# Attention and binary convolution on one core: four more places for z in the last stage, outputs of resident images first

### What does this kernel compute?

```python
# layer 0
g_x = conv1x1(xf, Wg, bg).transpose(0, 2, 1)
theta_x = conv1x1(xf, Wth, bth).transpose(0, 2, 1)
phi_x = conv1x1(xf, Wph, bph)
f = jnp.einsum('bnc,bcm->bnm', theta_x, phi_x)
y = jnp.einsum('bnm,bmc->bnc', softmax(f), g_x).transpose(0, 2, 1)
wy = conv1x1(y, Ww, bw)
z = (wy - mean) * rsqrt(var + EPS) * gamma + beta + x   # mean, var over batch and points
# layer 1
a = sign(z)
y = conv3x3(a, alpha * sign(weights))                   # 256 -> 256 channels, padding 1
out = (y - mu) * rsqrt(var + EPS) * gamma + beta + z    # mu, var over batch and points
```

### What was edited?

Four more images get a place of their own for z in the last stage: in the two plane buffers (`v_inner`, `v_outer`), in the convolution weights (`wu`) and in the projection weights, for which `wproj` and `ww16` become one tile `w16` of 4 KB per partition. Three of these places are free when the last convolution has read them, the fourth (which also holds `m_first`) when VectorE has added it. The ring then serves 8 images instead of 12, so each of its slots is filled once for the last stage and no load is issued in that stage. The outputs' order changes from an alternation of ring and resident images to: the 20 resident images, the four new places, the eight of the ring.

```diff
-LATE_Y, LATE_X = 3, 17
+LATE_Y, LATE_X, LATE_P = 3, 17, 4
 SLOTS = 8
-RINGED = B - LATE_Y - LATE_X
+RINGED = B - LATE_Y - LATE_X - LATE_P
...
-        wproj = sb("wproj", [P, 3, KT, 2, IC], fp16)
-        ww16 = sb("ww16", [P, 2, C], fp16)
+        w16 = sb("w16", [P, 2 * N], fp16)
+        wproj = w16[:, 0:3 * KT * 2 * IC].rearrange("p (a k b i) -> p a k b i", a=3, k=KT, b=2)
+        ww16 = w16[:, 3 * KT * 2 * IC:2 * N].rearrange("p (b i) -> p b i", b=2)
...
+        late_p = (v_inner.ap().rearrange("p s a r j -> p (s a r j)").bitcast(fp32)[:, 0:N],
+                  v_outer.ap().rearrange("p s r q j -> p (s r q j)").bitcast(fp32)[:, 0:N],
+                  wu.ap().rearrange("p k d a o -> p (k d a o)").bitcast(fp32)[:, 0:N],
+                  w16.ap().bitcast(fp32))
...
         ring_images = list(range(B - RINGED, B))
-        resident = list(range(LATE_Y)) + list(range(B - RINGED - 1, LATE_Y - 1, -1))
+        planes_place = list(range(LATE_Y + LATE_X, LATE_Y + LATE_X + LATE_P))
+        resident = list(range(LATE_Y)) + list(range(LATE_Y + LATE_X - 1, LATE_Y - 1, -1))
         pieces = [(resident[0], slice(0, HALF)), (resident[0], slice(HALF, N))]
-        pieces += [(b, slice(0, N)) for b in ring_images[0:4] + [
-            b for two in zip(resident[1:], ring_images[4:]) for b in two] + resident[1 + RINGED - 4:]]
+        pieces += [(b, slice(0, N)) for b in resident[1:] + planes_place + ring_images]
...
+            def load_late_p(i):
+
+                if i == LATE_P - 1:
+                    eng.wait_ge(partial_ready[1], B)
+                else:
+                    eng.wait_ge(conv_done[1], PLANES * B - (2 if i == 0 else 0))
+                eng.dma_start(late_p[i], z_dram[planes_place[i], 1]).then_inc(late_p_loaded[i], 16)
...
                 if half == 0:
                     for i, b in enumerate(range(B - 1, -1, -1)):
+                        if i == B - 1:
+                            load_late_p(0)
                         eng.wait_ge(out_ready, i + 1)
                         eng.dma_start(out_v[b, 0], z_slot[i % SLOTS]).then_inc(out_stored[i % SLOTS], 16)
                         if i >= 2:
                             refill(i - 2)
...
+                    load_late_p(1)
+                    load_late_p(2)
                     refill(B - 2)
+                    load_late_p(3)
                     refill(B - 1)
                 else:
                     for i, (b, cols) in enumerate(pieces):
...
-                        if i >= 4 and pieces[i - 2][0] in ring_images[0:RINGED - SLOTS]:
-                            refill(B + ring_images.index(pieces[i - 2][0]))
```

More of the change, by code:

```diff
@@ L217, in build @@
         sb("gap4", [P, 2048], u8)
-        m_first = wproj.ap().rearrange("p a k b i -> p (a k b i)").bitcast(fp32)[:, 0:HALF]
+        m_first = w16.ap().bitcast(fp32)[:, 0:HALF]
         sb("gap3", [P, 1024], u8)
@@ L282, in build @@
         late_loaded, late_x_loaded = sem("late_loaded"), [sem(f"late_x_loaded{i}") for i in range(LATE_X)]
+        late_p_loaded = [sem(f"late_p_loaded{i}") for i in range(LATE_P)]
         scaled_ready, out_ready = sem("scaled_ready"), sem("out_ready")
@@ L344, in tail_z @@
                 return z_slot[ring_images.index(b) % SLOTS]
+            if b in planes_place:
+                return late_p[planes_place.index(b)]
             return late_y[:, b] if b < LATE_Y else late_x[:, b - LATE_Y]
@@ L1058, in turn_out @@
                         eng.wait_ge(z_loaded[k % SLOTS], slot_loads(k % SLOTS, B // SLOTS + k // SLOTS))
+                    elif b in planes_place:
+                        eng.wait_ge(late_p_loaded[planes_place.index(b)], 16)
                     elif b < LATE_Y:
```

### Where does the old version spend its time?

One profiled execution on the slowest core, in us unless ns is written; L12 is line 12 of the kernel. 1 busy time (PEld: TensorE's weight loads), 2 busy tenths in 40 slices (PEclk: granted clock), 3 DMA queues, 4 the chain that ended last, 5 costly groups with the idle time before them and its releaser, 6 DMA issues. The chain is left out here.

```text
span 1468.5 us, 30554 instructions
## 1 busy us (share of the span) xinstructions
PE 1381.7 (94%) x9164; PEld 828.0 (56%) x9164; DVE 1321.4 (90%) x2198; ACT 1181.7 (80%) x1758; POOL 430.9 (29%) x394
## 2 busy tenths in 40 slices
PE   6999999999999999999999999989999999999940
PEld 3666666666666666666666666664444444444420
DVE  5989899999999999999999999978888888999996
ACT  5898888888888888888888877856777777788886
POOL 4544345434543444344434444210000000000000
PEclk9999999999999999999999999999999999999975
DMA  6989888899888888998889899979999998777789
GB/s 194 206 196 228 212 218 200 221 212 220 204 214 213 218 205 214 213 223 202 214 214 223 206 217 232 229 169 327 329 332 323 331 322 295 257 250 264 265 295 405
DMA packets 654231, 356.52 MB, mean 243 GB/s; under 512 B 603504, under 2 KB 604400, under 8 KB 653936
## 3 DMA queue, kind: packets, MB, share of 16 engines
q1 hardware_dynamic: 654192, 356.05, 88.8%
HBM read 121.64 MB, written 83.89 MB: 140 GB/s over the span
## 5 line engine op out<-in xcount | busy, mean ns | idle before, releaser
L1167 PE MATMUL psum<-tp 128*128 128x512 f16 x1536 | 374.0, 379 | 4.7 <-POOL tp L509 4.7
L816 DVE SCALAR_TENSOR_TENSOR p<-p,rden 128x1024 bf16<-128x1024 f32 x255 | 359.7, 1410 | 3.4 <-ACT p L579 2.8
L812 DVE TENSOR_SCALAR_CACHE_REDUCE p<-psum 128x1024 f32<-128x1024 f32 x256 | 312.1, 1219 | 52.5 <-PE psum L1167 48.9
L579 ACT ACTIVATE p<-p,rden 128x1024 f16<-128x1024 f32 x256 | 294.0, 1148 | 73.2 <-DVE rden L795 71.6
L607 ACT ACTIVATE p<-psum,shift 128x1024 f32<-128x1024 f32 x256 | 285.0, 1113 | 73.8 <-DVE p L812 73.1
L1078 PE MATMUL psum<-pT,g 128*128 128x256 f16 x1024 | 279.9, 273 | 5.5 <-ACT y L588 2.4
L1080 PE MATMUL psum<-pT,g 128*128 128x256 f16 x1024 | 279.9, 273 | 0.0
L1079 PE MATMUL psum<-pT,g 128*128 128x256 bf16 x1024 | 279.8, 273 | 0.0
L1167 PEld LDWEIGHTS psum<-tp 128*128 128x128 f16 x1536 | 147.5, 98 | 163.7 <-POOL tp L509 4.9
L525 POOL TENSOR_TENSOR y<-y 128x256 f16<-128x256 f32 x127 | 96.7, 762 | 437.3 <-DVE y L758 437.3
L517 POOL TENSOR_TENSOR x<-x 128x512 bf16<-128x512 f32 x126 | 186.9, 1484 | 24.7 <-ACT x L603 24.7
(11 more groups left out here) (152 smaller groups left out, 2323.5 us busy)
## 6 DMA issues: line engine op xcount, KB each, us to landing
xb<-x SPq DMA_DIRECT2D x32, 1024.0 KB, 8.4
z_scratch<-zb SPq DMA_DIRECT2D x32, 1024.0 KB, 10.3
x<-x SPq DMA_DIRECT2D x31, 1024.0 KB, 5.9
y_scratch<-y SPq DMA_DIRECT2D x32, 512.0 KB, 3.0
yb<-y_scratch SPq DMA_DIRECT2D x32, 512.0 KB, 5.4
xb<-z_scratch SPq DMA_DIRECT2D x22, 512.0 KB, 4.8
out<-zb SPq DMA_DIRECT2D x22, 512.0 KB, 3.0
out<-xb SPq DMA_DIRECT2D x22, 512.0 KB, 3.0
```

What stands on the lines that cost most here:

```text
L579: eng.activation(p16[:, nt % RING, 0], p32[:, nt % 2], ACT.Copy, scale=rden[:, nt % 2:nt % 2 + 1]).then_inc(phi_ready, 1)
L812: eng.tensor_scalar(p32[:, t % 2], S[t % 2].rearrange("p a n -> p (a n)"), -SCORE_F, None, ALU.mult, ALU.min, accum_out=shift[:, t % 2:t % ...
L816: eng.scalar_tensor_tensor(p16_lo[:, nt % RING], p32[:, nt % 2], rden[:, nt % 2:nt % 2 + 1], p16[:, nt % RING, 0], op0=ALU.mult, op1=ALU.s ...
L1167: last = eng.matmul(S[t % 2][:, h], tp16[:, par, 0, stat, rows], tp16[:, par, 1, mov, h * HALF:(h + 1) * HALF], start=(stat == 0 and mov = ...
```

### How fast was the old version?

| | before |
|---|---|
| median of 3 runs | 1470.36 us |
| time of the profiled execution | 1470.29 us |
| its span | 1468.5 us |
| TensorE (PE) busy | 1381.7 us, 94% |
| VectorE (DVE) busy | 1321.4 us, 90% |
| ScalarE (ACT) busy | 1181.7 us, 80% |
| mean DMA rate | 243 GB/s |
| first scaling of the last stage | 1417.44 us |

### Faster or slower?

About level: a run takes 0.15% less time than it did.

The changed kernel takes 1469.03 us (median; 1467.15 to 1472.06) where the kernel before takes 1470.88 us (1468.58 to 1472.36) beside it: a ratio of 0.9985, 95% interval 0.9979 to 0.9991. That is 2.2 us less, with 1.3 and 3.1 us as the ends of the interval, and inside the 0.2% that counts as no difference.

What follows compares the result with a forecast made beforehand. The prediction took the last stage as bound by transfers; 2.7 us of idle DMA time plus 0.2 to 0.3 us is filled by moved loads, so 1470.36 - 3.0 gives 1467.3 us, range 1465.6 to 1469.0.

Steps and rivals of the forecast that it cites:

- its second case: Last stage: the moved loads fill the idle DMA time only partly, near 1468.3 us, within 0.2%; chance of same 0.42.
- The order costs nothing: Outputs of the last stage: one image costs VectorE 1.2 us wherever it lies; ring images come last, long after their loads.
- Bound by transfers, with about 8 us of slack of VectorE and ScalarE: Last stage: DMA engines are behind, share 1.03 at 420 GB/s until close to the end; VectorE and ScalarE have slack.
- The term that was mis-sized: Before the first outputs: four moved loads, needing 6.5 us, fill all idle DMA time, 2.7 us plus 0.2 to 0.3 us.
- four windows: Idle DMA time in 1408 to 1410, 1412 to 1414, 1418 to 1420, 1420 to 1422: 0.44, 0.78, 0.88, 0.64 us.
- The rival of a slowdown: Six loads bunched at 1413 us delay the first outputs, eat the gain, add 3 us: 1473.4 us; chance of slower 0.04.

### Why was the prediction right, and where its sum was off?

The prediction read the last stage as bound by transfers, said that the change removes no bytes, and so priced it by the DMA time that lay idle before the first outputs: 3.0 us, 1467.3 us in all, with 1465.6 to 1469.0 as range. The kernel takes 1469.03 us beside 1470.88 us before, a ratio of 0.9985 (0.9979 to 0.9991), which is 2.2 us (1.3 to 3.1). Against the 1470.36 us from which the prediction started, that is 1468.2 us. The direction was right, and so was the mechanism in the main. The size was not: the most weight lay on a gain just over 0.2%, and the measured 0.15% is just under, where the prediction had put its second case, a partial fill of the idle time with 1468.3 us.

**Main cause.** The gain comes from four loads of 512 KB that used to be issued among the outputs of the last stage and now fill idle DMA time ahead of the first of them. In a stretch of 21.8 us that opens 9.2 us before the first scaling of the last stage, the 16 DMA engines had a busy share of 0.87 before and 0.99 after, where full engines show 1.03: 3.4 us of idle time became 0.8 us, with the same 22.2 MB from the start of the stretch to the end of the span. The controlled run is the changed kernel with only those four loads issued in the last stage again: its share in that stretch is 0.85, and from its first scaling to its end it takes 51.06 us, the length of the kernel before, where the changed kernel takes 48.75 and 49.68 us in two profiles. The whole of that run came to 0.9995 (0.9986 to 1.0004) of the kernel before. The whole times alone do not separate it from the changed kernel, whose two sets of runs came to 0.9985 and 0.9993; the length of the last stage does.

**"The order costs nothing."** Right. With the early loads and the old alternation of ring and resident images the kernel took 0.9984 (0.9974 to 0.9993) of the time before, and 47.97 us for the last stage. Fewer refills behind stores bring nothing by themselves either: the run with the loads put back had none and gained nothing in the last stage.

**"Bound by transfers, with about 8 us of slack of VectorE and ScalarE."** The bound was right. With the four loads left out altogether (four images then lack their z) the last stage took 44.97 us, 3.8 us less than the changed kernel's 48.75 us and 4.7 us less than its 49.68 us, at the same work of the computing engines; the whole came to 0.9958 (0.9942 to 0.9973). The 8 us hold as an estimate: before the change the span ends 11.3 us after the last shift is done (1457.2 us), and a store of 512 KB out of `zb` took 3.0 us from issue to landing in the median. With the four loads left out the last shift is done at 1460.2 us and the span ends at 1465.4 us, 5.2 us later, which leaves about 2 us of slack by the same sum.

On the rate, the last stage moves data at 420 GB/s from 1433 to 1463 us before the change, with a program on one core only. The Trainium skill, HBM Reference, Specifications (TRN2), gives about 358 GB/s as one core's share of its HBM and says that a core streaming alone measures near 425 GB/s. This case agrees with the second figure; with the first, an estimate for the 22.2 MB from the start of the stretch on is 62 us, where 60.3 us before and 58.0 us after were measured.

**The term that was mis-sized.** The prediction took the filled idle time as gained in full. The time from the start of the stretch to the end of the span can be taken apart by the shares (idle time is length x (1.03 - share) / 1.03; all in us). The last column is not a part of the sum; it says how far apart the 16 parts of the last store landed, from the first to the last of the 16 increments that its semaphore received, as the trace holds them:

| | idle in the first 21.8 us | idle in the last 5 us | the rest | sum | last store lands over |
|---|---|---|---|---|---|
| before | 3.4 | 1.3 | 55.6 | 60.3 | 0.9 |
| after, first profile | 0.8 | 2.3 | 54.9 | 58.0 | 2.0 |
| after, second profile | 1.1 | 3.2 | 54.6 | 58.9 | 2.9 |
| new places and order, loads late | 3.8 | 1.3 | 55.2 | 60.3 | 0.6 |
| early loads, old order | 1.1 | 1.7 | 54.4 | 57.2 | 1.4 |
| two loads early, two late | 1.3 | 1.8 | 55.8 | 58.9 | 1.7 |

The early idle time shrank by 2.6 and 2.3 us. The forecast had counted 3.0 us of it in four windows and said that the loads would fill all; 3.4 us lay there, and 0.8 and 1.1 us stayed. The term that it lacked is the second column: 1.0 and 1.9 us are given back at the very end. There the mean share does not fall from 1.03 to 0 at once, as it does within about 1 us in the kernel before and in the runs with the loads late or left out, but over 2 to 3 us; in the second profile it stands at 0.18 three microseconds before the end of the span and at 0.06 a microsecond and a half before it. So a few of the 16 DMA engines finish late, and the kernel waits for the slowest. That the engines of one transfer finish independently, and that its semaphore is complete only with all 16, is what the Trainium skill, DMA: Bandwidth & Descriptors, section Why a DMA increments its semaphore by 16 and not by 1, says. The falling share and the increments, each at its own time, agree with it.

The third column, 0.7 and 1.0 us less after the change, works the other way, and the prediction put it at nothing: idle time alone gives 1.6 us (2.6 less 1.0) and 0.4 us (2.3 less 1.9) of the 2.3 and 1.4 us by which the last stage is shorter. So the sum came as near as it did by two errors that partly cancel. The column is 55.2 to 55.8 us in the three profiles with loads among the outputs and 54.4 to 54.9 us in the three without, at the same bytes: a load among the stores also seems to keep the engines busy while less is moved, as in this row of the kernel before, where 420 GB/s is usual:

```profile
1426.00:1428.00 2.00, 0.00 (x0) 0.00 (x0) 2.00 (x3) 1.91 (x3) 0.00 (x0) 0.50 0.98 213
```

No run separates this part from the filled idle time, and single profiles differ by tenths of a microsecond in it.

**Where the uneven end comes from.** It is carried through the stage from its start. In the changed kernel the last load issued ahead of the outputs landed over 2.1 us in the first profile and over 3.0 us in the second, and the last store, 40 us later, over 2.0 and 2.9 us: with the queue full all the way, the lagging engines never caught up. In the kernel before, that load landed over 1.3 us, but then the share fell to 0.56 in 1418 to 1420 us, and the first two stores landed over 0.2 us each. The four loads issued among its outputs opened the lag again, to 0.9 us, and it stayed there to the end. With the four loads left out there was 1.3 us at the last load and 0.3 us at the last store. So the idle moments that the change fills were also those in which lagging engines caught up.

**What stays open.** Why the lag at the last load is 1.1 to 1.3 us in some profiles and 1.5 to 3.0 us with loads early is not settled. Where the loads crowd, in 1415.9 to 1417.0 us of the second profile after, single packets took up to 1.4 us, against 0.16 us for most; that these make the lag is only argued, as the trace does not say which engine a packet was on. Nor is the whole gain known well: the second set of runs of the changed kernel came to 0.9993 (0.9983 to 1.0003), so about 1 to 2 us. The 1.1 us by which the last stage starts later in the first profile after is there already at 1409.68 us (1408.58 us before), ahead of the first moved load at 1410.53 us, and so is no effect of the moved loads; over all seven profiles the last stage starts anywhere from 1417.2 to 1421.1 us.

**The rival of a slowdown.** Six loads bunched before the first outputs were said to be able to delay them and lose 3 us, by running at the low shares of 0.61 to 0.78. The delay came, the loss did not. The first two stores, half an image each, took longer from issue to landing (last number, us, median), before and then after:

```profile
out<-late_y SPq DMA_DIRECT2D x2, 256.0 KB, 2.0
```

```profile
out<-late_y SPq DMA_DIRECT2D x2, 256.0 KB, 6.3
```

But the engines were busy meanwhile: in 1420 to 1422 us, when the first outputs are stored, the share is 1.03 at 412 GB/s where it was 0.68 at 255 GB/s.

### What carries over to other kernels?

In a stage bound by transfers, price a transfer that is moved earlier by the DMA time that is idle before the point where the queue fills for good: add up window length x (full share - share) / full share, and take the full share from the stretch that never pauses. Here two of the four loads already brought the idle time from 3.4 to 1.3 us; for what no longer fits into the holes only fewer bytes help (2.1 MB less: about 4 us less). A queue that never pauses also carries the lag of its slowest engine to the end, so count part of the filled idle time as lost there: 1.0 and 1.9 us here, of 2.6 and 2.3 us. Beyond this sum, the stage was 0.7 and 1.0 us shorter here, perhaps because no load stood among the stores any more. When a change is worth 0.1% and the stages before it jitter by more, compare the stage from a fixed instruction on, and profile the same program twice before reading tenths of a microsecond.

### What did the runs show that was not expected?

The end of a drain is not sharp. With full queues the last 5 us held between 1.1 and 3.2 us of idle DMA time by the mean share, and two profiles of the same program differed by 0.9 us there (2.3 and 3.2 us). This is about the whole difference between their last stages, 48.75 and 49.68 us. The 16 parts of one store keep their distance while the queue is full: in the second profile each of the last eight stores landed over 2.9 to 3.0 us.
